# Moving the last head layer of nodes without edges into the loop of the first head layer

## The diff under test

`HiLastGat` is no longer the work beside the second scores stage, which now has nothing beside it (`Alone`). Its stages join the lists of `first_gat_phase`; its scatters follow the row gathers of that loop, 14 pairs behind. The store's lag there goes from 10 to 12. Its arithmetic is unchanged.

```diff
-        edge_scores(nc, g, HEADS, g["scores2"], HiLastGat)
+        edge_scores(nc, g, HEADS, g["scores2"], Alone)
...
 class HiLastGat:
-    def __init__(self, ph, nc, g, banks, more):
+    def __init__(self, ph, g):
...
-        in_turn(sp, [(0, 1, loads)])
+        return [(0, 1, loads)]
...
-        in_turn(act, [(12, 1, outs), (5, 1, stds), (2, 1, elus)])
+        return [(12, 1, outs), (5, 1, stds), (2, 1, elus)]
...
-        in_turn(dve, [(7, 1, weights), (3, 1, ys)], steps, links=(0, 1), rounds=3)
+        return [(7, 1, weights), (3, 1, ys)]
...
 def edge_scores(nc, g, heads, src, beside):
-                ahead = 36
                 for t in range(ETILES):
-                    if late and t % GT == 0 and t // GT >= ahead:
-                        hi.scatter(pool, t // GT - ahead)
                     pool.indirect_dma_start(got[:, t, :], None, src, ...)
-                if late:
-                    for m in range(PAIRS - ahead, PAIRS):
-                        hi.scatter(pool, m)
-                    hi.finish(pool)
...
 def first_gat_phase(nc, g):
+    SCATTER = 14
+        hi = HiLastGat(ph, g)
...
                     gathers(pool, rows[m % RG], table, g["srcpos"], m, got[m % RG])
+                    if m >= SCATTER:
+                        hi.scatter(pool, m - SCATTER)
+                for m in range(PAIRS - SCATTER, PAIRS):
+                    hi.scatter(pool, m)
+                hi.finish(pool)
...
-                in_turn(sp, [(0, 0, load_lo), (10, 0, stores)])
+                in_turn(sp, [(0, 0, load_lo), (12, 0, stores)] + hi.on_sync(sp))
...
-                in_turn(act, [(7, 0, copies), (9, 0, rows_), (4, 0, elus)])
+                in_turn(act, [(7, 0, copies), (9, 0, rows_), (4, 0, elus)] + hi.on_scalar(act))
...
-                in_turn(dve, [(5, 0, lifts), (3, 0, joins), (2, 0, carries), (0, 0, hots)], steps, links=(2, 0))
+                in_turn(dve, [(5, 0, lifts), (3, 0, joins), (2, 0, carries), (0, 0, hots)] + hi.on_vector(dve, steps), steps, links=(2, 1), rounds=3)
```

More of the change, by code:

```diff
@@ L1597, in __init__ @@
         row = [P, GT, D]
-        self.passed, self.step = ph.sem("passed_hi"), ph.sem("vector_step_hi")
+        self.passed = ph.sem("passed_hi")
         self.p, self.ex, self.above, self.x3 = ([ph.sb(f"{k}{s}", row) for s in range(R)] for k in ("phi", "exhi", "abovehi", "x3hi"))
@@ L1614, in finish, with on_sync @@
         all_scattered(pool, self.scattered)
-    def sync(self, sp):
+    def on_sync(self, sp):
         def loads(t):
@@ L1621, in loads, with on_scalar @@
             load(sp, self.x3s, self.x3, self.in_x3, t, ETILES)
-        in_turn(sp, [(0, 1, loads)])
-    def tensor(self, pe):
-        pass
-    def scalar(self, act):
+        return [(0, 1, loads)]
+    def on_scalar(self, act):
         def elus(t):
@@ L1641, in outs, with on_vector @@
             self.stat.scaled(act, self.o[t.slot(self.RG)], self.y[t.slot(self.RG)], t).then_inc(self.made, 1)
-        in_turn(act, [(12, 1, outs), (5, 1, stds), (2, 1, elus)])
-    def vector(self, dve):
+        return [(12, 1, outs), (5, 1, stds), (2, 1, elus)]
+    def on_vector(self, dve, steps):
         R, stat = self.R, self.stat
-        steps = Steps(dve, self.step)
         def ys(t):
@@ L1663, in weights, with __init__, sync, tensor @@
             yield from stat.weights(dve, steps, t)
-        in_turn(dve, [(7, 1, weights), (3, 1, ys)], steps, links=(0, 1), rounds=3)
+        return [(7, 1, weights), (3, 1, ys)]
+class Alone:
+    def __init__(self, ph, nc, g, banks, more):
+        pass
+    def sync(self, sp):
+        pass
+    def tensor(self, pe):
+        pass
+    def scalar(self, act):
+        pass
+    def vector(self, dve):
+        pass
 def sage_phase(nc, a, g):
@@ L1861, in edge_scores @@
     kept = HEADS if gat else 0
-    late = beside is HiLastGat
     with Phase(nc) as ph:
```

## The computation

```python
def _gat_conv(x, W, att_src, att_dst, b, src, dst):
    h = (x @ W).reshape(n, HEADS, HID)
    e = leaky_relu(a_s[src] + a_d[dst], 0.2)
    m = segment_max(e, dst); ex = exp(e - m[dst])
    alpha = ex / segment_sum(ex, dst)[dst]
    return segment_sum(h[src] * alpha[:, :, None], dst).reshape(n, 256) + b
...
src = concatenate([edge_index[0], loop]); dst = concatenate([edge_index[1], loop])
h = elu(_gat_conv(x, W1, ...))
h = elu(_gat_conv(h, W2, ...))
...
x = _layernorm(x + h)
```

## Baseline

| what | us |
|---|---|
| median of 3 runs | 6567.19 (6548.34 to 6568.35) |
| profiled execution: its own time | 6558.64 |
| profiled execution: span | 6556.9 |
| first instruction of the second scores stage | 5348.4 |
| first row gather of the last loop | 5961.8 |
| granted clock over the span | 0.819 |

### One profiled run, no edit

The page is one execution under the profiler, slowest core; times in us unless marked ns, Lnnn a source line. Parts: engine busy times, 40 slices in busy tenths (PEclk is TensorE's granted clock), DMA queues, the critical chain, the costliest instruction groups (busy, mean ns, idle before and its releaser), DMA issues. The chain is left out here.

```text
span 6556.9 us, 110833 instructions
## 1 busy us (share of the span) xinstructions
PE 4933.0 (75%) x24742; PEld 3960.3 (60%) x24742; DVE 4777.7 (73%) x16418; ACT 3220.5 (49%) x6941; POOL 3389.3 (52%) x3190
## 2 busy tenths in 40 slices
PE   2978869959998999797877899998959992003443
PEld 2514447847777888776655688888747771002343
DVE  5797768857886687597656787884568955458997
ACT  0007867746664355155666444441635535572554
POOL 0067777767774720264333322224715547774777
PEclk6559989979998899699999999996979985555555
DMA  2005679524444676286666555654746655563555
GB/s 63 1 4 182 200 145 159 179 89 139 142 135 125 206 242 226 64 249 199 198 181 176 195 197 193 200 188 135 206 130 189 185 158 167 145 183 113 184 182 156
DMA packets 695419, 1050.70 MB, mean 160 GB/s; under 512 B 233386, under 2 KB 293245, under 8 KB 695072
## 3 DMA queue, kind: packets, MB, share of 16 engines
q1 hardware_dynamic: 561760, 786.19, 38.8%
q0 software_dynamic: 133312, 261.08, 15.5%
HBM read 627.62 MB, written 420.63 MB: 160 GB/s over the span
## 5 line engine op out<-in xcount | busy, mean ns | idle before, releaser
L968 POOL DMA_INDIRECT rows<-t_p,srcpos x396 | 452.1, 1142 | 421.2 <-POOLq L140 181.3
L968 POOL DMA_INDIRECT rows<-t_z,srcpos x198 | 224.1, 1132 | 557.6 <-PE pa L2495 449.8
L1917 POOL DMA_INDIRECT got<-t_scores,srcpos x396 | 424.5, 1072 | 124.0 <-issue 123.7
L2861 PE MATMUL pg<-rows,hot 128*128 128x256 f32 x396 | 236.9, 702 | 303.1 <-DVE ag L2909 290.7
L968 POOL DMA_INDIRECT rows<-t_x,srcpos x198 | 198.2, 1001 | 484.2 <-POOLq L140 383.5
L968 POOL DMA_INDIRECT rows<-t_xz,srcpos x198 | 201.5, 1018 | 358.6 <-PE pa L2323 280.0
L1951 PE MATMUL bank<-ident,cols 128*99 128x128 f32 x36 | 6.4, 346 | 463.7 <-DVE cols L2014 463.7
L673 POOL DMA_INDIRECT nodelo<-t_holes,rankx x198 | 205.9, 1040 | 276.5 <-DMA t_holes<-holesT 216.5
L1011 DVE SCALAR_TENSOR_TENSOR aT<-aT,wside 128x2 f32<-128x2 f32 x1584 | 272.9, 214 | 57.3 <-ACT aT L1756 10.5
L1933 PE MATMUL bank<-bytile,hot 128*128 128x8 f32 x1188 | 254.4, 361 | 49.1 <-DVE hot L1988 49.1
L2861 PEld LDWEIGHTS pg<-rows,hot 128*128 128x128 f32 x396 | 103.8, 322 | 309.1 <-issue 255.1
(11 more groups left out here) (578 smaller groups left out, 17741.8 us busy)
## 6 DMA issues: line engine op xcount, KB each, us to landing
t_x<-x SPq DMA_DIRECT2D x198, 256.0 KB
t_p<-p SPq DMA_DIRECT2D x198, 256.0 KB
phi<-t_p SPq DMA_DIRECT2D x198, 256.0 KB
plo<-t_p SPq DMA_DIRECT2D x198, 256.0 KB
slotb<-t_slotrow SPq DMA_DIRECT2D x66, 576.0 KB, 4.1
t_x<-x1s SPq DMA_DIRECT2D x99, 256.0 KB
t_xz<-x1s SPq DMA_DIRECT2D x99, 256.0 KB
xs<-t_x SPq DMA_DIRECT2D x99, 256.0 KB
```

Of the source, the lines that this page charges most:

```text
L968: pool.indirect_dma_start(out[:, j, :], None, table, bass.IndirectOffsetOnAxis(idx[:, m * GT + j:m * GT + j + 1], 0), bounds_check=table.s ...
L1917: pool.indirect_dma_start(got[:, t, :], None, src, bass.IndirectOffsetOnAxis(g["srcpos"][:, t:t + 1], 0), bounds_check=P * NQ - 1, oob_is_ ...
L2861: pe.matmul(pg[:, j, 0:D], hot[s][:, j, :], rows[r][:, j, :], start=True, stop=True)
```

## Expected

The score gathers were to bound the scores stage (-272 us) and VectorE the joint loop at 6.6 us a pair (+228 us): -44 us, giving 6523 us, with 6465 to 6610 us eight times in ten.

## On the chip

The edit saved 0.56% of the run time.

The changed kernel takes 6519.46 us (median of 6 runs, 6513.55 to 6539.34) where the kernel before, in 6 runs, takes 6562.62: a ratio of 0.9944, 95% interval 0.9931 to 0.9958, so 43 us or 0.56% faster. The profiled execution took 6519.74 us, its span is 6518.0 us against 6556.9.

The account below looks back on a forecast made before the run.

Parts of the forecast that it names:

- two large terms: Second scores stage 272 us shorter without the moved layer; first head loop 228 us longer with it.
- the forecast gain of 44 us: Whole kernel: -272 us in the scores stage plus 228 us in the first head loop.
- the tail that uses them: End of the second scores stage, after the gathered scores: 64 us before and after the change.
- 198 gathers at 1.38 us: Second scores stage: the score gathers alone take 273 us together, with the one-hot products hidden beneath them.
- this pair of figures: First head loop: VectorE has 6.4 us a pair, 3.93 plus 2.45; the similar last loop keeps it 95% busy.
- The way to the other side: First head loop: TensorE granted 0.50, 8.6 us a pair, loop 425 us longer, kernel about 6720; slower by over 0.3%: 0.22.
- The margin to the break-even: First head loop: 6.6 us a pair taken against a break-even pace of 7.1, called thin.

## Afterwards

### Why the prediction came out right, and which step of it missed

The prediction, 6523 us, lies 4 us above the measured 6519.46, and its two large terms were each near: the scores stage shorter by 272 us forecast and 276.7 measured, the first head loop longer by 228 forecast and 245.7 measured. That the totals agree so closely is partly luck: of the forecast gain of 44 us the two stages gave 31, and the profiled execution has 8 us more from stages that the change does not touch, less than the 20 us by which runs of the kernel before differ.

**Main cause, shown.** The kernel is faster because the last layer of nodes without edges cost 276 us beside the last scores and costs 246 us inside the first head loop, and the 30 us between the two prices are the gain. With the layer left out of both places the kernel took 6269.26 us (the kernel before, on the same chip, 6551.37), its scores stage 337.2 us in place of 613.5 and its first head loop 450.3 us in place of the changed kernel's 696.7.

**What the layer cost beside the scores.** The prediction said that the layer stood between the gathered scores and the tail that uses them, and that without it 198 gathers at 1.38 us set the stage; both held (1.35 measured). It left open whether GpSimd or the arithmetic held the stage. The kernel before without the layer's scatters took 6459.84 us and its scores stage 522.4: 91 us of the 276 went with the scatters, which share GpSimd's one queue with the gathers, and 185 us stayed with the layer's arithmetic at 3.5 us a pair.

**What it costs in the loop.** The prediction let VectorE set the pace of the first head loop with the layer in it (the joint loop), with 6.4 us of work a pair and 95% busy, and took 6.6 us. The mean is right, 6.59 us from the first of the 99 pairs to the last where it was 4.30 before, but its make-up is not, and that it fits is luck. The step that missed is this pair of figures, work of 6.4 us and a share of 95% carried over from the last loop. The work is 6.0 us a pair (241 instructions of VectorE in 100 us are 15.4 pairs, 92.6 us busy), and most pairs take 6.15 us: in a full stream VectorE starts the next instruction before the last one's record ends (one began at 5154.38 us and took 0.69, the next began at 5154.99), which it seldom did where it was half idle and the layer took 2.45 us a pair. Against that stand pauses at the return of VectorE's loop, about 5 us in each of 8 returns, which bring its share down to 86 to 93%. With VectorE's program written out and nothing else changed, the kernel took 6480.36 us (ratio to the kernel before 0.9889, interval 0.9869 to 0.9910; the changed kernel has 0.9944), its loop 38 us less. The two misses nearly cancelled.

**What the forecast of the loop lacked.** It priced the pace alone and put the loop's ends at nothing. From the first pair to the last the loop grew by 224.5 us, close to the 228 forecast; the other 21 us are its filling and emptying, 50.5 us where they were 29.3. A part of them is the drain behind the last scatters: from VectorE's last instruction to the next stage 22 us pass, where it was 13, and without the layer's scatters 8. What the rest of the ends consists of was not taken apart.

**That VectorE sets it is shown by its own load.** With the layer's statistics over a quarter of the features, an undisturbed pair took 5.75 instead of 6.15 us, just what VectorE's instructions had lost. But the loop gave back only 22.5 of 40 us, and VectorE then waited for ScalarE 19.2 us in all, where it had waited 4.7. Without the scatters in the loop, GpSimd 36% instead of 67% busy, an iteration of nine pairs kept its 61 us.

**The way to the other side did not come.** The prediction feared that TensorE, no longer full, would be granted 0.50, which would have given 6720 us. A lower clock came in part: TensorE, 100% busy before the change, was 76 to 79% busy in the joint loop and was granted 0.81 to 0.91 on the mean of 100 us, against 1.00. That lies between its two levels (1.2 and 2.4 GHz), with most of the time at 2.4. It did not set the pace: VectorE waited for TensorE's sums 1.0 us in the whole loop, where it had waited 33 us before. The margin to the break-even, forecast as 0.5 us a pair, was 0.3 (31 us on 99 pairs).

**Where a saving of 276 us went.** The slack in the loop was small, because the first head loop had TensorE at 100% and VectorE already at 92%. TensorE gave up its place as the bound after 0.4 us a pair (4.30 less VectorE's 3.9), and from there on nearly all of the layer's VectorE work was added to the time.

### What to carry to other kernels

Price work that moves between stages on the engine that will bind in each: take busy time per iteration from a stretch of the stage, add the newcomer's, and compare with what the old place really gives back, including the serial tail that stays. Then add what a deeper loop takes to fill and empty, 21 us here. Fill a loop until its second busiest engine is full, not its busiest; here the slack was 8% of VectorE, so only a tenth of the moved layer's cost became a gain. And when a loop's body grows, look at what its engines do at the branch back: a periodic idle stretch that no semaphore ends is worth testing with the loop written out.

### What the runs showed of the hardware

The return of a loop can cost microseconds, and whether it does depends on the body. In the joint loop VectorE lost about 5 us at each of 8 returns (3.2 and 1.8 us without a releaser), in the last loop of the kernel before 0.5 us at most of them, and in the old first head loop nothing that shows: pairs followed each other by 4.30 us throughout. (VectorE waited 0.3 us a pair for TensorE there, beneath which a very short pause would be hidden.) Written out, the joint loop has no such pause. The profile's count of instruction transfers goes along. First the changed kernel, then the one with VectorE's loop written out, then the one with the layer left out (packets, MB, share of 16 engines):

```profile
q14 instruction: 317, 2.59, 0.1%
```

```profile
q14 instruction: 288, 2.36, 0.1%
```

```profile
q14 instruction: 268, 2.20, 0.1%
```

The kernel before has 276. A program of VectorE that is longer by eight copies of the loop's body (11 in place of 3) needed 29 packets fewer, which fits a body that is fetched anew at each return. The Trainium skill, in "Runtime: NRT & Kernel Launch", section "Instruction fetch mechanics", says that fetching ahead is sequential and that a taken branch to a target outside the window of two pages forces a fetch before execution can go on; by that rule, pauses at the return of a long body and their absence in the straight program are to be expected, and this case agrees with 37 us of pauses against none. That the fetch itself is what VectorE waits for was not isolated: what is shown is that the pauses come with the branch. At what size of the body they set in was not tried.

The second surprise is ScalarE's nearness at 75 to 81% busy. When VectorE's work in the joint loop was cut by 40 us (statistics over a quarter of the features), 17.5 us of it did not arrive, and VectorE's wait for ScalarE had grown by 14.5 us. ScalarE's fixed order holds two table loads of 1.28 us in every third pair; that these are what makes it late was not tried.
